# Maxima over partitions for two quantisation scales: a transpose on PE in place of Pool's instruction, inside the stages' own blocks

### What does this kernel compute?

```python
def _act_fake_quant(x, clip_factor):
    scale = jax.nn.sigmoid(clip_factor) * jnp.max(jnp.abs(x)) / QMAX
    return jnp.clip(_ste_round(x / scale), -QMAX - 1.0, QMAX) * scale
...
xq = _act_fake_quant(x, clip_x[0])
gate = jnp.einsum('bsh,ih->bsi', xq, _weight_fake_quant(w_gate))
up = jnp.einsum('bsh,ih->bsi', xq, _weight_fake_quant(w_up))
h = _act_fake_quant(jax.nn.silu(gate) * up, clip_down[0])
return jnp.einsum('bsi,hi->bsh', h, _weight_fake_quant(w_down))
```

### Which lines change?

The two blocks of `quant_scale` and their barriers go. Their work stands at the head of the next stage's block, with three semaphores of its own for each scale (`scaling0_*`, `scaling1_*`). The maximum over partitions is now taken in two steps: PE transposes the column of 128 partial maxima, read as 128 x 128 with a step of zero along the free axis, into PSUM, so that each partition holds all 128 values in a row; then VectorE reduces that row. In B, PE's steps wait for all four copies of folded weights by ScalarE; in C, for the one copy. SyncE's load of the convolution's matrix stands at the head of C's block, and its loads in B stand in the block that now begins with the scale. The turn strings of stages B, C and E are others; those of A are the same, written in another order. The diff without the lines of the strings:

```diff
@@ -399,6 +399,7 @@
         tokens_in = ctx.enter_context(nc.semaphore("tokens_in"))
 
         prep_dve, prep_act, prep_pool = (ctx.enter_context(nc.semaphore(f"prep_{e}")) for e in ("dve", "act", "pool"))
+        scalings = [{e: ctx.enter_context(nc.semaphore(f"scaling{k}_{e}")) for e in ("dve", "act", "pe")} for k in "01"]
         taps_stored = ctx.enter_context(nc.semaphore("taps_stored"))
         film_step = ctx.enter_context(nc.semaphore("film_step"))
         toeplitz_loaded = ctx.enter_context(nc.semaphore("toeplitz_loaded"))
@@ -1895,68 +1896,32 @@
 
         nc.all_engine_barrier(sems_to_clear=cleared)
 
-        def quant_scale(at, clip, out_at):
-
+        def scale_pe(pe, scaling):
+
+            pe.wait_ge(scaling["dve"], 1)
+            tr(M.ps[3][:, 1, 0:128], bc(M.small[0][:, 1:2], [128, 128]), ident).then_inc(scaling["pe"], 1)
+
+        def scale_act(act, scaling, clip):
+            nc.scalar.activation(M.small[0][:, 0:1], M.col(clip), ACT.Exp, scale=-1.0).then_inc(scaling["act"], 1)
+
+        def scale_dve(dve, scaling, at, out_at):
             mx, cur = M.maxima, M.small[0]
-            dve_step, act_step, pool_step, pe_step = chain
-            with nc.Block() as block:
-                @block.sync
-                def _(sp):
-                    if out_at == 18:
-
-
-                        sp.wait_ge(taps_stored, 16)
-                        src = bass.AP(taps_dram.tensor, 0, [[1, S], [2 * S - 1, D], [1, S]])
-                        sp.dma_start(M.toeplitz, src).then_inc(toeplitz_loaded, 16)
-
-                @block.tensor
-                def _(pe):
-                    if out_at == 18:
-                        pe.wait_ge(loaded["l3a"], count["l3a"])
-                        mm(M.ps[0][:, 0, 0:128], W["l3a_wv"], W["l3a_wo"], start=True, stop=True).then_inc(pe_step, 1)
-                    else:
-                        for v in range(9):
-                            last = tr(M.ps[v // 3][:, 0, v % 3 * 128:v % 3 * 128 + 128],
-                                      q_raw[:, v * 128:v * 128 + 128], ident)
-                        last.then_inc(pe_step, 1)
-                        mm(M.ps[3][0:DC, 0, :], W["l2x_wvT"], W["l2x_film"], start=True, stop=True).then_inc(pe_step, 1)
-
-                @block.scalar
-                def _(act):
-                    nc.scalar.activation(cur[:, 0:1], M.col(clip), ACT.Exp, scale=-1.0).then_inc(act_step, 1)
-                    if out_at == 16:
-                        act.wait_ge(pe_step, 1)
-                        for k, name in enumerate(("l1f_gateT", "l1f_upT", "l1f_downT")):
-                            nc.scalar.activation(W[name], M.ps[k][:, 0, 0:384], ACT.Copy).then_inc(act_step, 1)
-                        act.wait_ge(pe_step, 2)
-                        nc.scalar.activation(W["l2x_vf"][0:DC, :], M.ps[3][0:DC, 0, :], ACT.Copy).then_inc(act_step, 1)
-                    else:
-                        act.wait_ge(pe_step, 1)
-                        nc.scalar.activation(W["l3a_wvo"], M.ps[0][:, 0, 0:128], ACT.Copy).then_inc(act_step, 1)
-
-                @block.gpsimd
-                def _(pool):
-                    pool.wait_ge(dve_step, 1)
-                    G.partition_all_reduce(cur[:, 2:3], cur[:, 1:2], 128, bass.bass_isa.ReduceOp.max)\
-                        .then_inc(pool_step, 1)
-
-                @block.vector
-                def _(dve):
-                    V.tensor_reduce(cur[:, 1:2], mx[:, at:at + 8], AX, ALU.max).then_inc(dve_step, 1)
-                    dve.wait_ge(act_step, 1)
-                    V.tensor_scalar(cur[:, 3:4], cur[:, 0:1], 1.0, None, ALU.add).then_inc(dve_step, 1)
-                    dve.wait_ge(dve_step, 2)
-                    V.reciprocal(cur[:, 4:5], cur[:, 3:4]).then_inc(dve_step, 1)
-                    dve.wait_ge(dve_step, 3)
-                    dve.wait_ge(pool_step, 1)
-                    V.tensor_scalar(mx[:, out_at:out_at + 1], cur[:, 2:3], cur[:, 4:5], 1.0 / QMAX, ALU.mult, ALU.mult)\
-                        .then_inc(dve_step, 1)
-                    dve.wait_ge(dve_step, 4)
-                    V.reciprocal(mx[:, out_at + 1:out_at + 2], mx[:, out_at:out_at + 1]).then_inc(dve_step, 1)
-            nc.all_engine_barrier(sems_to_clear=cleared)
-
-
-        quant_scale(0, "clip_x", 16)
+            dve_step, act_step, pe_step = (scaling[e] for e in ("dve", "act", "pe"))
+            V.tensor_reduce(cur[:, 1:2], mx[:, at:at + 8], AX, ALU.max).then_inc(dve_step, 1)
+            dve.wait_ge(act_step, 1)
+            V.tensor_scalar(cur[:, 3:4], cur[:, 0:1], 1.0, None, ALU.add).then_inc(dve_step, 1)
+            dve.wait_ge(dve_step, 2)
+            V.reciprocal(cur[:, 4:5], cur[:, 3:4]).then_inc(dve_step, 1)
+            dve.wait_ge(pe_step, 1)
+            V.tensor_reduce(cur[:, 2:3], M.ps[3][:, 1, 0:128], AX, ALU.max).then_inc(dve_step, 1)
+            dve.wait_ge(dve_step, 4)
+            V.tensor_scalar(mx[:, out_at:out_at + 1], cur[:, 2:3], cur[:, 4:5], 1.0 / QMAX, ALU.mult, ALU.mult)\
+                .then_inc(dve_step, 1)
+            dve.wait_ge(dve_step, 5)
+            V.reciprocal(mx[:, out_at + 1:out_at + 2], mx[:, out_at:out_at + 1]).then_inc(dve_step, 1)
+            dve.wait_ge(dve_step, 6)
+
+        scaling = scalings[0]
         E = Events(sems, st_ffn_up())
         with nc.Block() as block:
             @block.sync
@@ -1968,7 +1933,17 @@
 
             @block.tensor
             def _(pe):
+                act_step, pe_step = scaling["act"], scaling["pe"]
+                scale_pe(pe, scaling)
+                for v in range(9):
+                    last = tr(M.ps[v // 3][:, 0, v % 3 * 128:v % 3 * 128 + 128],
+                              q_raw[:, v * 128:v * 128 + 128], ident)
+                last.then_inc(pe_step, 1)
+                mm(M.ps[3][0:DC, 0, :], W["l2x_wvT"], W["l2x_film"], start=True, stop=True).then_inc(pe_step, 1)
+
                 def program(s):
+                    if s < 4:
+                        pe.wait_ge(act_step, 2 + s)
                     yield from ffn_up_pe(pe, E, s)
 
                 E.in_turns(pe, TURNS["B"]["pe"], program)
@@ -1976,6 +1951,13 @@
             @block.scalar
             def _(act):
                 table["exp_ln"] = False
+                act_step, pe_step = scaling["act"], scaling["pe"]
+                scale_act(act, scaling, "clip_x")
+                act.wait_ge(pe_step, 2)
+                for k, name in enumerate(("l1f_gateT", "l1f_upT", "l1f_downT")):
+                    nc.scalar.activation(W[name], M.ps[k][:, 0, 0:384], ACT.Copy).then_inc(act_step, 1)
+                act.wait_ge(pe_step, 3)
+                nc.scalar.activation(W["l2x_vf"][0:DC, :], M.ps[3][0:DC, 0, :], ACT.Copy).then_inc(act_step, 1)
 
                 def program(s):
                     yield from ffn_up_act(act, E, s)
@@ -1984,6 +1966,8 @@
 
             @block.vector
             def _(dve):
+                scale_dve(dve, scaling, 0, 16)
+
                 def program(s):
                     yield from ffn_up_dve(dve, E, s)
 
@@ -1992,13 +1976,27 @@
         nc.all_engine_barrier(sems_to_clear=cleared)
 
 
-        quant_scale(8, "clip_down", 18)
+        scaling = scalings[1]
         E = Events(sems, st_ffn_down(), st_norm("n1f."), st_ret(), st_norm("n2a."),
                    st_film())
         with nc.Block() as block:
+            @block.sync
+            def _(sp):
+
+                sp.wait_ge(taps_stored, 16)
+                src = bass.AP(taps_dram.tensor, 0, [[1, S], [2 * S - 1, D], [1, S]])
+                sp.dma_start(M.toeplitz, src).then_inc(toeplitz_loaded, 16)
+
             @block.tensor
             def _(pe):
+                act_step, pe_step = scaling["act"], scaling["pe"]
+                scale_pe(pe, scaling)
+                pe.wait_ge(loaded["l3a"], count["l3a"])
+                mm(M.ps[0][:, 0, 0:128], W["l3a_wv"], W["l3a_wo"], start=True, stop=True).then_inc(pe_step, 1)
+
                 def program(s):
+                    if s == 0:
+                        pe.wait_ge(act_step, 2)
                     yield from ffn_down_pe(pe, E, s)
                     yield from norm_pe(pe, E, s, "n1f.")
                     yield from ret_pe(pe, E, s, "n1f.xTc")
@@ -2010,6 +2008,10 @@
             @block.scalar
             def _(act):
                 table["exp_ln"] = False
+                act_step, pe_step = scaling["act"], scaling["pe"]
+                scale_act(act, scaling, "clip_down")
+                act.wait_ge(pe_step, 2)
+                nc.scalar.activation(W["l3a_wvo"], M.ps[0][:, 0, 0:128], ACT.Copy).then_inc(act_step, 1)
 
                 def program(s):
                     yield from norm_full_act(act, E, s, "n1f.")
@@ -2021,6 +2023,8 @@
 
             @block.vector
             def _(dve):
+                scale_dve(dve, scaling, 8, 18)
+
                 def program(s):
                     yield from ffn_down_dve(dve, E, s)
                     yield from norm_dve(dve, E, s, "n1f.", "l1f.y")
```

(51 more changed lines are left out.)

### What did one profiled run look like?

One profiled execution on the slowest core, in us unless ns is written; L12 is line 12 of the kernel. 1 busy time (PEld: TensorE's weight loads), 2 busy tenths in 40 slices (PEclk: granted clock), 3 DMA queues, 4 the chain that ended last, 5 costly groups with the idle time before them and its releaser, 6 DMA issues. The chain is left out here.

```text
span 711.3 us, 12325 instructions
## 1 busy us (share of the span) xinstructions
PE 583.1 (82%) x3941; PEld 492.1 (69%) x3941; DVE 498.2 (70%) x2083; ACT 393.6 (55%) x1204; POOL 177.5 (25%) x284
## 2 busy tenths in 40 slices
PE   5997898998998999884669559736799996989975
PEld 4994887986995899673655226412789975789954
DVE  2978878958329477683656997995436678677586
ACT  5574456674584478633337435642496455793445
POOL 0036992204103200140024015210303022312140
PEclk9598997998999999998879658955889999699997
DMA  8700000000000000001695000000000000000000
GB/s 305 256 1 0 2 0 2 8 1 1 1 1 0 2 1 1 0 1 28 232 294 129 1 0 0 2 0 1 3 1 2 1 1 1 16 1 2 1 0 16
DMA packets 26820, 23.46 MB, mean 33 GB/s; under 512 B 1826, under 2 KB 23426, under 8 KB 26756
## 3 DMA queue, kind: packets, MB, share of 16 engines
q1 hardware_dynamic: 26708, 22.54, 10.6%
q0 software_dynamic: 48, 0.13, 0.0%
HBM read 22.01 MB, written 0.65 MB: 32 GB/s over the span
## 5 line engine op out<-in xcount | busy, mean ns | idle before, releaser
L439 ACT ACTIVATE work<-ps 128x256 f32<-128x256 f32 (+7 forms) x368 | 160.5, 460 | 148.4 <-PE ps L1391 24.4
L575 PE MATMUL ps<-ctx_all,early 96*128 96x154 f32 x640 | 98.4, 307 | 3.1 <-ACT work L439 2.5
L575 PEld LDWEIGHTS ps<-ctx_all,early 96*128 96x128 f32 x640 | 91.4, 199 | 6.4 <-ACT work L439 3.7
L639 PE MATMUL ps<-work,x_all 128*128 128x308 f32 x160 | 52.7, 469 | 7.2 <-ACT x_all L439 4.1
L720 POOL TENSOR_TENSOR xb<-xs_all,late 128x128 f32<-128x128 f32 x32 | 13.6, 427 | 154.3 <-DVE xs_all L482 143.5
L482 DVE TENSOR_SCALAR xs_all<-y,stat 128x128 f32<-128x128 f32 x96 | 37.2, 390 | 15.8 <-ACT stat L439 14.8
L1770 POOL TENSOR_TENSOR late<-late 128x256 f32<-128x256 f32 x64 | 44.3, 735 | 15.8 <-DVE late L1705 11.1
L439 ACT ACTIVATE stat<-stat,eps 128x1 f32<-128x1 f32 x120 | 34.6, 292 | 24.5 <-DVE stat L476 23.9
L639 PEld LDWEIGHTS ps<-work,x_all 128*128 128x128 f32 x160 | 30.7, 207 | 21.5 <-ACT x_all L439 6.9
L439 ACT ACTIVATE work<-work 128x128 f32<-128x128 f32 (+2 forms) x72 | 33.2, 465 | 20.7 <-DVE work L694 19.5
L450 PE MATMUL ps<-late,xs_all 128*128 128x128 f32 x88 | 26.5, 309 | 21.7 <-DVE xs_all L482 21.5
(11 more groups left out here) (375 smaller groups left out, 1533.5 us busy)
## 6 DMA issues: line engine op xcount, KB each, us to landing
early<-taps_by_channel SPq DMA_DIRECT2D x1, 8192.0 KB, 31.6
late<-in_l2f_gate SPq DMA_DIRECT2D x1, 640.0 KB, 4.6
late<-in_l2f_up SPq DMA_DIRECT2D x1, 640.0 KB, 5.7
late<-in_l2f_down SPq DMA_DIRECT2D x1, 640.0 KB, 6.9
x_all<-in_xT SPq DMA_DIRECT2D x1, 512.0 KB, 3.3
early<-in_l0x_wqT SPq DMA_DIRECT2D x1, 512.0 KB, 5.6
early<-in_l0x_wo SPq DMA_DIRECT2D x1, 512.0 KB, 6.9
xs_all<-in_xS SPq DMA_DIRECT2D x1, 512.0 KB, 7.7
```

Of the source, the lines that this page charges most:

```text
L439: return nc.scalar.activation(out, src, func, **kw)
L575: last = mm(piece_at(s, heads)[:, i * 2 * SK:(i + 1) * 2 * SK], W[p + name][:, (h + i) * 128:(h + i) * 128 + 128], ctx_pair, start=True, s ...
L639: last = mm(flat(s, 204 + j * 4 * SK, 4 * SK), M.x[s][:, :], keys_of(p, s, g)[:, j * 4 * SK:(j + 1) * 4 * SK], start=True, stop=True)
```

### What were the times without the change?

| | before |
|---|---|
| median of 3 runs | 707.35 us (707.31 to 708.06) |
| the profiled execution's own time | 713.06 us |
| its span | 711.3 us |
| PE busy | 583.1 us (82%) |
| DVE busy | 498.2 us (70%) |
| ACT busy | 393.6 us (55%) |
| POOL busy | 177.5 us (25%) |
| granted TensorE clock, mean | 0.882 of full speed |

### What was expected?

Where the change acts, a serial chain fenced by barriers (maxima, scale, quantised tokens) was taken as the bound, not PE or DVE throughput. 4.6 + 1.0 + 0.6 = 6.2 us, so 707.35 - 6.2 = 701.2 us, range 698.3 to 703.8.

### Did it help?

Faster: a run takes 0.84% less time than it did.

| | before | after |
|---|---|---|
| median of the timed runs | 706.63 us (14 runs, 701.82 to 710.16) | 699.55 us (14 runs, 695.62 to 703.51) |
| ratio | | 0.9916, 95% interval 0.9886 to 0.9945 |
| the profiled execution's own time | 713.06 us | 695.62 us |
| its span | 711.3 us | 693.8 us |
| PE, DVE, ACT, POOL busy | 583.1, 498.2, 393.6, 177.5 us | 570.6, 497.4, 392.4, 176.5 us |

The ratio says 5.9 us less (706.63 x 0.0084; 3.9 to 8.1 by the interval). The two medians differ by 7.1 us, but the runs of each kernel scatter over 8 us, so the text goes by the ratio and its interval. The two spans differ by 17.5 us, three times as much: the profiled execution of before is slower than all its timed runs, that of after is the fastest of its own. So the spans as a whole must not be subtracted; the stretches that the change touches can be.

A forecast was written before the change was run, and what follows sets the result against it.

The forecast's parts named there:

- the prediction's reading of the second scale: Second scale: Pool took 0.35 us and was not waited for; ScalarE's table load (1.28) and exponential come last and stay.
- PE's first product: First scale: without Pool and the barrier, PE's first product starts near 331.1 in place of 335.70, 4.6 us earlier.
- the copies of the folded weights on ScalarE: First scale: PE's first product then waits for these four copies, ended at 330.29 before, about 331.0 with the added transpose.
- The clock of the first products: Behind the first scale: PE idles about 2 us, not 6; products may run at full clock, up to 1.5 us, counted 0.6.
- the 0.91 of the stretch from 324 to 334: Around the first scale: granted clock taken as 0.91 before the gap, 0.50 in 334 to 339, 1.00 after.
- The second scale: Between 353.69 and 354.91: only the barrier goes (1.2 us), one small reduce (0.2) comes in; 1.0 us gained.
- The turn strings: Later stages: new turn orders counted as nothing, give or take 1.5 us; with clock loss, the strongest way to about 709 us.

### Why was the prediction right, and which of its terms were off?

**The main cause: the first scale waited for the start of Pool's first reduction over partitions, and the change leaves nothing to start.** In the kernel before, DVE's partial maximum was ready at 327.5 us and Pool's instruction, itself 0.38 us long, ran at 332.9; DVE idled 5.51 us. After the change PE's transpose followed DVE's maximum at once, and DVE idled 0.16 us. The kernel's median went from 706.63 to 699.55 us; the ratio of the runs is 0.9916 (0.9886 to 0.9945), or 5.9 us; in the traces the first scale with the stage behind it is 4.2 us shorter (24.0 to 19.8) and the second scale 1.0 (3.52 to 2.51), together 5.2. The prediction said 6.2 us less, 701.2 us, with a range from 698.3 to 703.8.

**That it was the start and not the reduction was the prediction's reading of the second scale, where the same instruction took 0.35 us and nobody waited.** Three runs bear it out. With one more reduction on Pool at the end of the stage before, where Pool idles, and nothing else changed, DVE's wait fell from 5.51 to 0.17 us and the kernel gained 3.2 us (ratio 0.9954, 0.9926 to 0.9982). With Pool's instruction kept, but moved with the rest of the scale into the stages' own blocks, DVE's wait grew to 7.12 us and nothing was gained (1.0003, 0.9976 to 1.0031). With both, the extra reduction and the move, it was 0.9883 (0.9852 to 0.9915); the changed kernel with the same order on PE (the weights' transposes first) had 0.9882 (0.9845 to 0.9918) beside the same runs. So the transposition as such is worth nothing that the runs resolve beyond a Pool that has been started. The move of the blocks gained nothing while the start stood in the chain; in that kernel the start was also 1.6 us longer and the new turn strings cost some 0.9 us, so what the move alone is worth is not isolated. With Pool started but the blocks left, about half of the gain was there. Of such a start the Trainium skill says, in "GPSIMD Engine Reference", section 2.1 on instruction dispatch, that the first call to a freshly loaded kernel pays a load of approximately 6 us with no visible instruction in the profile. The traces agree in kind: idle time that the profile puts down to "issue". From the end of the instruction that Pool waited for to the start of its first reduction it was 5.4 us before the change (327.51 to 332.94), 5.7 for the extra reduction, and 7.0 with weight loads in flight. What the time is spent on, no trace here shows.

**PE's first product: forecast 4.6 us earlier, measured 3.5.** The prediction rightly named what would take over, the copies of the folded weights on ScalarE, but put their end at about 3.7 us behind the block's start, 0.7 later than before the change; they ended after 4.5, and PE's first product came after 4.8, before the change after 8.35. It took the duration of the nine transposes of weights from the trace of before, where they ran at full clock:

```profile
327.35 1.18 PE L1919 MATMUL ps<-late,q_raw 128*128 128x128 f32 x9 [1.18 <-PEq L1896]
```

After the change they ran at 1.2 GHz and took 2.13 us. PE now first waits for DVE's maximum, so its idle time ahead of the first instruction is 1.39 us in place of 1.18. In all five traces in which the weights' transposes came first, their gap was 1.17 to 1.18 us and they took 1.18 us; in both with the column's transpose first the gap was 1.39 to 1.40 us and they took 1.92 to 2.13. With the weights' transposes put ahead of the scale's, and all else as in the changed kernel, they took 1.18 us again and the first product came after 3.2 us. So this loss goes with the order on PE, and is avoidable; that it is the clock's answer to the gap and not to something else in that order is not shown.

**The clock of the first products: counted at 0.6 us, measured 1.4.** From PE's first product to the first silu it was 2.97 us before (335.70 to 338.67) and 1.61 after (327.22 to 328.83). The line of the first silu before:

```profile
338.67 0.49 ACT L439 ACTIVATE work<-ps 128x384 f32<-128x384 f32 x1 [2.73 <-PE ps L1007]
```

After the change the clock had been down since the transposes but was back at 1.00 by 326, while PE idled only 0.89 us ahead of the products. The prediction held up to 1.5 us possible and took less than half. It also read the 0.91 of the stretch from 324 to 334 as the clock ahead of the gap; that stretch holds most of the gap. In rows of 1 us the clock was 1.00 up to 332, fell in the row from 332 to 333 (0.62) and was 0.50 from 333.

**The second scale: forecast 1.0 us, measured 1.0.** Pool was never what ended the wait there; ScalarE's table load of 1.28 us was, before and after. Only the barrier went.

**The turn strings: counted as nothing, give or take 1.5 us.** The kernel before with the new strings alone measured 1.0003 (0.9978 to 1.0028), the new blocks with the old strings 0.9932 (0.9905 to 0.9959). Inside this nothing, the strings of stage B (behind the first scale) cost 0.9 to 1.0 us in the traces, and those of stage C (behind the second) perhaps give 1 us back. That the sum came out near the measured one is in part luck, as errors of its terms cancel: 1.1 too much at the first product, 0.8 too little for the clock, 0.9 for B's strings not seen. Together they make 5.0 of the forecast 6.2 us, where the traces have 5.2.

**What the pair of profiles would have told falsely.** Their spans differ by 17.5 us. Of this 5.0 is stage A (all ahead of the first scale), whose instructions are the same in both and which ran at a clock of 0.92 in one and 0.96 in the other; over six traces of the same stream, and a seventh with two instructions more on Pool, it took 322.4 to 329.2 us. Another 5.5 is stage C, which took 139.5 us in the profiled execution of before and 134.6 and 135.3 in two other traces with its turn strings. Most of that arose in one place, and again at Pool. Here is Pool's first instruction in C with the instruction of DVE that it waits for, in the kernel before:

```profile
363.96 0.41 DVE L1129 TENSOR_TENSOR work<-ps,late 128x256 f32<-128x256 f32 x1
...
368.42 0.71 POOL L1136 TENSOR_TENSOR work<-work 128x256 f32<-128x256 f32 x1 [16.41 <-issue]
...
370.30 2.08 PE L1076 MATMUL ps<-work 128*128 128x512 f32 x2 [2.95 <-POOL work L1168]
```

in the kernel before with the extra reduction:

```profile
360.22 0.41 DVE L1130 TENSOR_TENSOR work<-ps,late 128x256 f32<-128x256 f32 x1
361.15 0.72 POOL L1137 TENSOR_TENSOR work<-work 128x256 f32<-128x256 f32 x1 [12.54 <-DVE work L1130]
```

and in the changed kernel:

```profile
353.89 0.41 DVE L1130 TENSOR_TENSOR work<-ps,late 128x256 f32<-128x256 f32 x1
...
354.46 0.73 POOL L1137 TENSOR_TENSOR work<-work 128x256 f32<-128x256 f32 x1 [40.77 <-DVE work L1130]
```

In the profiled execution of before, Pool began 4.05 us behind DVE's result, and PE waited 2.95 us for Pool. Against the kernel with the extra reduction, which runs C by the same strings, DVE had fallen 4.2 us behind by its next instruction, of 4.9 us in the whole stage. In the five traces with Pool's reduction at the second scale this delay was 4.05, 1.04, 0.52, 0.17 and 0.16 us; in the three without it, 0.15 to 0.16. So the change takes away a second delay that the forecast didn't have, though not one of a fixed size. Whether the timed runs have it, and what it is, stays open.

### What carries over to other kernels?

Look at the first use of each kind of instruction on Pool apart from the later ones: if the first shows microseconds of idle time put down to "issue" and the next ones none, put a dummy use into an idle place earlier, or take the work off Pool. Measure the dummy use before rewriting the operation: with one added reduction it had about half of this gain. Look also at Pool's next instruction of another kind behind such a reduction. When a long wait is taken out of a chain, the next in line is already in the trace (here copies of weights that nobody had waited for), and its durations must be taken at the clock that it will have. Give PE the work that waits for nothing first, and the work that waits for another engine behind it; here this made the stage 1.6 us shorter in the trace (19.8 to 18.2), which the timed runs don't resolve.

### What did the runs show of the hardware that had not been expected?

- PE's clock was down behind a gap only 0.2 us longer: 1.17 to 1.18 us of idle time ahead of the weights' transposes went with 1.00 in five traces, 1.39 to 1.40 us ahead of the column's transpose with 0.50 in two, behind the same instructions of the stage before. The length of the gap alone does not decide it: at the second scale of the changed kernel PE idled 2.86 us behind dense products, and the clock was still 0.93 in the row of the three products behind that gap. The rows of one microsecond each in the changed kernel, from the first scale's start on, show the fall to 0.50 and the clock back at 1.00 in the row from 326:

```profile
322.00:323.00 1.00, 0.38 (x2) 0.38 (x3) 0.48 (x3) 0.20 (x1) 0.00 (x0) 0.69 0.00 0
323.00:324.00 1.00, 1.00 (x7) 1.00 (x6) 0.76 (x4) 0.00 (x0) 0.00 (x0) 0.50 0.48 75
...
325.00:326.00 1.00, 1.00 (x3) 0.09 (x1) 1.00 (x7) 0.95 (x3) 0.00 (x0) 0.60 0.93 374
326.00:327.00 1.00, 0.33 (x1) 0.00 (x0) 0.11 (x1) 0.93 (x3) 0.00 (x0) 1.00 1.01 410
```

- Pool's start is not of one length: 5.4 to 5.7 us in four traces with no weight loads in flight, 7.0 us in one with the DMA engines busy for 0.99 to 1.03 of the time over most of it. The two come together; that one makes the other was not tested.
- Behind a reduction over partitions, Pool's next instruction of another kind came late in three of five traces, by up to 3.9 us against the traces without such a reduction (4.05 against 0.15 to 0.16 us behind DVE's result), though Pool had idled some 12 us by then. What spends the time is not shown.
